# Attention scores of all 16 heads per key block in four 32-row strips, with biases and residual in a new order

## What was changed

A unit is now a key block with all 16 heads: three units a batch instead of six. The scores come from eight matmuls over four strips of 32 rows, against a block-diagonal q of two heads (224 columns), and fill four PSUM banks, one for each strip; there is one such set of four banks instead of two pairs. Heads of the first two banks go the way of the old kind A, those of the other two the way of kind B. The negated maxima are taken in two instructions, the others in one over both banks; DVE's subtraction and its sums run over all 896 columns of the second half, and one reciprocal serves all 16 heads. The next scores wait for the eight exponentials and the subtraction of the unit before. There are three buffers of exponentials (16 heads each) instead of four (8 heads each). The projections, DVE's bias additions, the residual, the second layer norm and POOL's work stand in a new order, and the transposes of the second layer norm come a batch later. The router's logits are computed untransposed, with the activations as weights and 8 columns moving, so that ACT's copies and PE's transposes of them are gone. The second stage is as it was.

```diff
-RT = 2
+RT = 4
 HR = HG // RT
 RW = P // RT
...
-        S = [bank[0:KR, 2 * k:2 * k + 2, 0:4 * TQ] for k in range(2)]
+        S = bank[0:KR, 0:RT, 0:4 * TQ]
...
+            def scores(b, kt):
+                n = KT * b + kt
                 if kt == 0:
+                    pe.wait_ge(qbd_ready, G * b + G)
+                    pe.wait_ge(k_sb, G * b + G)
+                wait(pe, expa_done, n)
+                wait(pe, sub_done, n)
+                for g in range(G):
+                    for r in range(RT):
+                        rows = slice(RW * r, RW * (r + 1))
+                        last = mm(S[:, r, g * HR * TQ:(g + 1) * HR * TQ], kT[b % 2][rows, g, kt * KR:(kt + 1) * KR],
+                                  qbd[b % 2][rows, g, :, :], start=True, stop=True, tile_position=(RW * r, 0))
+                last.then_inc(qk_done, 1)
...
+                if has(b):
+                    scores(b, 0)
+                if has(b - 1):
+                    values(b - 1, 1)
...
+                    wait(pe, x2_ready, b - 1)
+                    project_v(b, (2,), J[0])
+                if has(b - 3):
+                    turn_xn2(b - 3)
+                if has(nxt):
+                    project_k(nxt, 0)
...
+                if has(b):
+                    scores(b, 1)
+                if has(b - 1):
+                    values(b - 1, 2)
+                if has(nxt):
+                    project_k(nxt, 1)
+                    project_q(nxt)
...
+                if has(b):
+                    scores(b, 2)
+                    values(b, 0)
+                if has(nxt):
+                    pe.wait_ge(k_sb, G * nxt + 1)
+                    project_v(nxt, (0, 1), J[2])
...
+                if has(b - 1):
+                    project_o(b - 1)
...
+            def exps(b, kt):
+                n = KT * b + kt
+                wait(act, pv_done, n + 1 - PRING)
+                for h in range(HA):
+                    if h % 4 == 0:
+                        act.wait_ge(maxa_done, 2 * n + h // 4 + 1)
+                    last = nc.scalar.activation(prob[n % PRING][:, h, :], S[:, h // 4, (h % 4) * TQ:(h % 4 + 1) * TQ],
+                                                ACT.Exp, bias=mx[n % 2][:, h:h + 1], accum_out=zz[n % 2][:, h:h + 1])
+                last.then_inc(expa_done, 1)
+                act.wait_ge(sub_done, n + 1)
+                nc.scalar.activation(prob[n % PRING][:, HA:H, :], prob[n % PRING][:, HA:H, :], ACT.Exp).then_inc(expb_done, 1)
...
+                for r in range(2):
+                    nc.vector.tensor_reduce(m[:, r, :], heads[:, r, :, :], AX.X, ALU.max, negate=True).then_inc(maxa_done, 1)
+                nc.vector.tensor_reduce(m[:, 2:4, :], heads[:, 2:4, :, :], AX.X, ALU.max).then_inc(maxb_done, 1)
+                dve.wait_ge(maxb_done, n + 1)
+                wait(dve, pv_done, n + 1 - PRING)
+                nc.vector.tensor_tensor(prob[n % PRING][:, HA:H, :].rearrange("k (r h) q -> k r h q", r=2), heads[:, 2:4, :, :],
+                                        m[:, 2:4, :].unsqueeze(3).to_broadcast([KR, 2, 4, TQ]), ALU.subtract).then_inc(sub_done, 1)
...
+                if has(b):
+                    maximum(b, 0)
+                if has(b - 1):
+                    one_over_sum(b - 1, 2)
+                if has(b):
+                    add_bv(b, (2,), J[0])
+                if has(b - 2):
+                    variance(b - 2)
+                if has(b):
+                    maximum(b, 1)
+                    one_over_sum(b, 0)
+                if has(b - 1):
+                    pick_heads(b - 1)
...
+                if has(b):
+                    maximum(b, 2)
+                    one_over_sum(b, 1)
+                if has(b + 1):
+                    add_bv(b + 1, (0, 1), J[2])
+                if has(b - 1):
+                    residual(b - 1)
```

More of the change, by code:

```diff
@@ L32 @@
 KT, KR = 3, 125
-UNITS = G * KT
-KIND = "ABABAB"
+PAIRS = B * KT
+HA = 8
 NE, FF = 8, 1024
@@ L45 @@
 EPS = 1e-5
-RING = 4
+PRING, VRING = 3, 2
 def columns(*parts):
@@ L128, in build @@
         qbd = [late.take(P, G, HR, TQ) for _ in range(2)]
-        prob = [late.take(KR, HG, TQ) for _ in range(RING)]
+        prob = [late.take(KR, H, TQ) for _ in range(PRING)]
+        vs = [late.take(KR, H, D) for _ in range(VRING)]
         qs = [late.take(P, G, TQ) for _ in range(2)]
@@ L139, in build @@
         xnT = early.take(P, EC, TQ)
-        vs = [early.take(KR, P) for _ in range(RING)]
         bvb = early.take(KR, E)
@@ L143, in build @@
         b2b = early.take(TQ, E)
-        mx = [early.take(KR, HG) for _ in range(2)]
-        zz = [early.take(KR, HG) for _ in range(2)]
-        rz = [early.take(KR, HG) for _ in range(2)]
+        mx = [early.take(KR, H) for _ in range(2)]
+        zz = [early.take(KR, H) for _ in range(2)]
+        rz = [early.take(KR, H) for _ in range(2)]
         st1, mv1 = early.take(TQ, B, 6), early.take(TQ, B, 2)
@@ L200, in build @@
         XTp, Yp = bank[:, 6, :], [bank[:, 7, :], bank[:, 5, :]]
-        in_ctx, in_xn = late.whole[:, ctx_at:ctx_at + 2 * EC * TK], work[:, 0:2 * E]
-        LOGITS = [(4 * k, 4, in_ctx[0:NE, 4 * k * TQ:4 * (k + 1) * TQ], J[1 - k % 2]) for k in range(3)]
-        LOGITS += [(B - 4, 3, in_xn[0:NE, 0:3 * TQ], bank[:, 0, :]), (B - 1, 1, in_xn[0:NE, 3 * TQ:4 * TQ], bank[:, 1, :])]
+        LG = J[2][0:TQ, 0:B * NE]
         cst_in, gates_in, small_in = sem("cst_in"), sem("gates_in"), sem("small_in")
@@ L237, in build, with has, phase1 @@
         comb1, comb2, out_stored = sem("comb1"), sem("comb2"), sem("out_stored")
[L239 to L260, removed]
+        def has(b, lo=0, hi=B - 1):
+            return lo <= b <= hi
+        def phase1(step):
+            for b in range(-1, B + 3):
+                step(b)
         def tiles_loop(engine, tile_step):
@@ L407, in values @@
[L407 to L417, removed]
@@ new lines, in scores, with values @@
+                last.then_inc(qk_done, 1)
+            def values(b, kt):
+                n = KT * b + kt
+                pe.wait_ge(expa_done, n + 1)
+                pe.wait_ge(expb_done, n + 1)
+                pe.wait_ge(vs_ready, n + 1)
+                if kt == 0:
+                    wait(pe, oT_ready, b)
+                for g in range(G):
+                    for j in range(RT):
+                        first = g * HG + j * HR
+                        last = mm(O[32 * j:32 * j + 32, g * HR * TQ:(g + 1) * HR * TQ],
+                                  vs[n % VRING][:, first:first + HR, :].rearrange("k h d -> k (h d)"),
+                                  prob[n % PRING][:, (j * G + g) * HR:(j * G + g + 1) * HR, :], start=(kt == 0 and g == 0), stop=(kt == KT - 1),
+                                  tile_position=(0, 32 * j), skip_group_check=True)
+                last.then_inc(pv_done, 1)
@@ new lines, in turn_x, with turn_xn2 @@
+            def turn_x(b):
+                pe.wait_ge(xn_ready, b + 1)
+                if b == 0:
+                    pe.wait_ge(cst_in, 16)
+                wait(pe, qs_sb, b)
+                for c in range(EC):
+                    last = nc.tensor.transpose(J[1][:, c * TQ:(c + 1) * TQ], xn[b % 2][:, c * P:(c + 1) * P], ident[0:TQ, 0:TQ])
+                last.then_inc(xnT_ps, 1)
+            def turn_xn2(b):
+                pe.wait_ge(xn2_ready, b + 1)
+                pe.wait_ge(xnT_sb, min(b + 5, B))
+                if b + 5 > B:
+                    wait(pe, xn2T_sb, b)
+                for c in range(EC):
+                    last = nc.tensor.transpose(J[1][:, c * TQ:(c + 1) * TQ], xn2[b % 2][:, c * P:(c + 1) * P], ident[0:TQ, 0:TQ])
+                last.then_inc(xn2T_ps, 1)
@@ new lines, in project_k, with project_v @@
+            def project_k(b, g):
+                pe.wait_ge(ctx_in[b % 2], (b // 2 + 1) * 16)
+                if b == 0:
+                    pe.wait_ge(wkv_in, 16)
+                wait(pe, v_sb, 2 * b - 1 + g)
+                for c in range(EC):
+                    last = mm(J[2 - 2 * g][:, 0:TK], wkv_s[:, c, g * P:(g + 1) * P], ctx_s[b % 2][:, c, :],
+                              start=(c == 0), stop=(c == EC - 1))
+                last.then_inc(k_ps, 1)
+            def project_v(b, tiles, at):
+                for kt in tiles:
+                    for c in range(EC):
+                        last = mm(at[0:KR, (kt - tiles[0]) * E:(kt - tiles[0] + 1) * E], ctx_s[b % 2][:, c, kt * KR:(kt + 1) * KR],
+                                  wkv_s[:, c, E:2 * E], start=(c == 0), stop=(c == EC - 1))
+                last.then_inc(v_ps, 1)
@@ new lines, in project_q, with project_o @@
+            def project_q(b):
+                if b == 0:
+                    pe.wait_ge(wq_in, 16)
+                pe.wait_ge(xnT_sb, b + 1)
+                wait(pe, xn2T_sb, b - 3)
+                for g in range(G):
+                    for c in range(EC):
+                        last = mm(J[1][:, g * TQ:(g + 1) * TQ], wq_s[:, c, g * P:(g + 1) * P], xnT[:, c, :],
```

(176 more changed lines are left out.)

330 lines of the change are left out of this document (48 added, 282 removed).

## What the kernel has to compute

```python
q = (layernorm(x) @ Wq + bq)          # (16, 16 heads, 112, 16)
k, v = split(ctx @ Wkv + bkv)         # (16, 16 heads, 375, 16)
scores = einsum('bhqd,bhkd->bhqk', q, k) / math.sqrt(16)
attn = softmax(scores, axis=2)        # over the 112 queries
out = einsum('bhqk,bhkd->bhqd', attn, v)
x = x + tanh(g_xattn) * (out @ Wo + bo)
# layernorm(x) -> router (8 experts, top 2) + shared expert, gelu, width 1024
x = x + tanh(g_ffn) * (shared(layernorm(x)) + sum_of_2_experts(layernorm(x)))
```

## Where the time went without the edit

| | before |
| --- | --- |
| time, median of 3 (lowest to highest) | 693.54 us (692.83 to 695.02) |
| the profiled execution: time / span in the trace | 693.38 us / 691.3 us |
| busy over the span: PE, DVE, ACT, POOL | 94%, 46%, 48%, 29% |
| granted clock of PE, mean | 0.99 of full speed |

### Its profile

The page is one execution under the profiler, slowest core; times in us unless marked ns, Lnnn a source line. Parts: engine busy times, 40 slices in busy tenths (PEclk is TensorE's granted clock), DMA queues, the critical chain, the costliest instruction groups (busy, mean ns, idle before and its releaser), DMA issues.

```text
span 691.3 us, 13135 instructions
## 1 busy us (share of the span) xinstructions
PE 646.8 (94%) x4043; PEld 473.6 (69%) x4044; DVE 314.5 (46%) x579; ACT 334.8 (48%) x1302; POOL 202.4 (29%) x281
## 2 busy tenths in 40 slices
PE   4989999999999999979997999999999999999997
PEld 3444444444444444426895999999999999998996
DVE  1898888999988898885200000000000000000072
ACT  2577777777777777763130433334333333342230
POOL 2334544444444444431673000000000000001771
PEclk9999999999999999998999899999999999999999
DMA  8413921111111110005465455554655545540352
GB/s 214 115 68 136 307 80 45 45 45 45 46 45 46 45 45 22 2 14 186 140 185 205 154 204 167 176 195 160 205 173 167 199 167 190 182 152 30 94 153 66
DMA packets 40299, 84.97 MB, mean 123 GB/s; under 512 B 5365, under 2 KB 26562, under 8 KB 35650
## 3 DMA queue, kind: packets, MB, share of 16 engines
q1 hardware_dynamic: 36384, 76.76, 33.7%
q0 software_dynamic: 3072, 7.34, 3.4%
q10 hardware_dynamic: 802, 0.36, 0.2%
HBM read 67.93 MB, written 16.52 MB: 122 GB/s over the span
## 4 chain that ended last, share of the span: by engine, by line
PE 66%; POOL 9%; DVE 9%; ACT 7%; issue 7%; DMA 3%; POOLq 0%; SPq 0%; ACTq 0%; DVEq 0%
PE bank L612 18%; PE bank L625 17%; PE bank L403 9%; ACT W L684 6%; PE bank L456 6%; DVE work L807 5%; POOL slots_d L1069 4%; POOL W L1075 4%; PE bank L414 4%; PE bank L505 4%; PE bank L498 2%; PE bank L603 1%; DMA W<-in_wkv 1%; PE bank L575 1%; PE bank L442 1%
## 5 line engine op out<-in xcount | busy, mean ns | idle before, releaser
L684 ACT ACTIVATE W<-bank,work 125x112 f32<-125x112 f32 x384 | 130.1, 369 | 13.4 <-DVE work L807 11.6
L612 PE MATMUL bank<-work,W 128*128 128x128 f32 x1120 | 133.2, 278 | 0.0
L612 PEld LDWEIGHTS bank<-work,W 128*128 128x128 f32 x1120 | 130.4, 195 | 0.1
L956 DVE TENSOR_TENSOR work<-bank,b_s 128x256 f32<-128x256 f32 x35 | 14.8, 424 | 246.8 <-PE bank L625 246.8
L625 PE MATMUL bank<-W,work 128*128 x560 | 126.5, 379 | 0.0
L754 ACT ACTIVATE work<-bank,b_s 128x128 f32<-128x128 f32 x280 | 80.0, 368 | 76.3 <-PE bank L612 76.3
L403 PE MATMUL bank<-W 64*125 64x448 f32 x384 | 97.9, 585 | 16.6 <-ACT W L684 16.3
L625 PEld LDWEIGHTS bank<-W,work 128*128 128x128 f32 x560 | 103.8, 190 | 12.7
L1075 POOL DMA_INDIRECT W<-y_d,slot_i x32 | 31.1, 973 | 274.9 <-DMA y_d<-work 265.4
L807 DVE TENSOR_REDUCE work<-bank 125x8 f32<-125x896 f32 x96 | 102.9, 1072 | 12.7 <-PE bank L403 12.2
L684 ACT ACTIVATION_READ_ACCUMULATOR W<-bank,work 125x1 f32 x384 | 85.3, 222 | 0.0
(11 more groups left out here) (105 smaller groups left out, 633.6 us busy)
## 6 DMA issues: line engine op xcount, KB each, us to landing
W<-in_w SPq DMA_DIRECT2D x35, 1024.0 KB, 4.7
W<-in_w SPq DMA_DIRECT2D x32, 256.0 KB, 3.4
W<-in_ctxT SPq DMA_DIRECT2D x16, 375.0 KB, 2.9
slots_d<-W SPq DMA_DIRECT2D x1, 4480.0 KB, 17.8
work<-slots_d SPq DMA_DIRECT2D x35, 128.0 KB, 2.0
y_d<-work SPq DMA_DIRECT2D x35, 128.0 KB, 1.7
WS<-in_ws SPq DMA_DIRECT2D x4, 512.0 KB, 6.2
xall<-in_x SPq DMA_DIRECT2D x4, 448.0 KB, 12.8
```

The costliest lines, as they stand in the source:

```text
L612: last = mm(Hp[par][:, f // 4, (f % 4) * P:(f % 4 + 1) * P], W1[par][:, c * FF + f * P:c * FF + (f + 1) * P], xT[par][:, c, :], start=(c = ...
L684: last = nc.scalar.activation(prob[ring(s.par, u)][:, hh, :], S[u % 2][:, hh // 4, (hh % 4) * TQ:(hh % 4 + 1) * TQ], ACT.Exp, bias=mx[u % ...
```

## Expected

PE and DVE taking turns was said to bound the attention stage, with DVE setting the pace afterwards. Sixteen batches give 26 us, the logits perhaps 1, the second stage nothing: 693.5 - 27 = 666.5 us, range 657 to 683.

## On the chip

The kernel now needs 2.4% less time.

| | before | after |
| --- | --- | --- |
| time, median (lowest to highest) | 694.16 us (692.83 to 695.02), 4 runs | 677.0 us (674.96 to 680.51), 4 runs |
| the profiled execution: time / span | 693.38 / 691.3 us | 680.51 / 678.4 us |
| busy over the span: PE, DVE, ACT, POOL | 94%, 46%, 48%, 29% | 90%, 46%, 48%, 28% |
| granted clock of PE, mean | 0.99 | 0.967 |

The ratio is 0.9761, with a 95% interval of 0.9734 to 0.9788: 2.4% faster. The profiled execution is the slowest of the four. The two at 680.51 and 678.9 us had a mean clock of 0.967 and 0.969, the two at 675.1 and 674.96 us one of 0.977 and 0.974.

A forecast was written before the change was run, and what follows sets the result against it.

The forecast's parts named there:

- DVE becomes the engine that sets the pace: Attention stage: DVE needs 15.9 us a batch, PE about 14; with waits 16.4 us a batch, 1.65 less.
- The extra cost of starting one reduction more per key block: DVE in the attention stage: three more reductions start per batch, at about 0.1 us each by estimate.
- A milder risk: Attention stage: a stall in the new order, DVE reaching an addition before PE has its operand; no size given.
- Four row strips run side by side: Score matmuls on PE: 16 records take about 1.1 us per key block; 6.1 us a batch become 3.3.
- The strongest rival: Score strips not side by side: 16 records 3 us, batch 19.8, kernel about 721 us; chance of any slowdown over 0.3%: 0.07.
- The loop over the single set of score banks: Attention stage: scores, half a maximum, eight exponentials and handing over take 4.6 us, under DVE's 5.3 us per key block.
- Sixteen batches give 26 us.: Whole attention stage: 1.65 us less in each of sixteen batches gives 26 us.
- The shorter way to the logits may give 1 us.: End of the attention stage: a shorter way to the router logits may give 1 us.
- The share of the strips: Attention stage: four strips take work from PE, whose need falls from 16.8 to about 14 us a batch.

The follow-up runs named there:

- the kernel with both edits: Changed kernel with router logits spread over the batches and extra matmuls in PE's idle time at the start and the end: 673.9 us, ratio 0.9681.

## Looking back

### Why the prediction was right, and where it missed

The forecast was 666.5 us with a range of 657 to 683; the kernel went from 694.16 to 677.0 us. Direction and range hold, the gain is 17 us where 27 were expected.

What held:

- **DVE becomes the engine that sets the pace, at 16.4 us a batch.** Measured 16.33, from 18.05. DVE is busy 15.85 us of it (15.9 predicted), PE 13.72 (about 14). The extra cost of starting one reduction more per key block, put at 0.1 us by an estimate that no row gives, is 0.07: two half maxima take 1.14 us, one over both halves 1.08. With the maximum of one DVE instruction taken over half its columns, 0.47 us less per key block, the kernel ran in 660.25 us and a batch in 15.39. This is the main cause of the measured gain: PE is out of DVE's way, DVE's waits for PE, 4.7 us in 50 before and 2.4 of them for scores, are gone, and 13 batches became 22 us shorter. A milder risk named by the prediction, that DVE in the new order reaches an addition before PE has its operand, did not come true; it is the old order that had such waits, 0.77 us a batch.
- **Four row strips run side by side.** The strongest rival, that they don't, put a key block's 16 score records at 3 us and the kernel at 721. They take 1.04 us (1.1 predicted), at 373 ns for one record. The Trainium skill says that they can on its page "TensorEngine Tiling (Array Packing)", section "Key Properties": different tiles can load weights and multiply in parallel. The trace agrees, with 65 ns of busy PE for each record.
- **The loop over the single set of score banks stays hidden.** With one set of banks, the next scores wait until the exponentials and the subtraction have read the last ones. Scores, half a maximum, eight exponentials and back to scores were put at 4.6 us against DVE's 5.3 us per key block. DVE waits for no score in the steady part.

What missed:

- **"Sixteen batches give 26 us."** Only the 13 between batch 2 and batch 15 gave it, 22.0 us. The sum multiplied a steady period by all batches and took the start and the end of the stage as they were. Each became longer instead: the way from batch 0 to batch 2 by 1.0 us (where two shorter batches would have saved 3.5), batch 15 by 2.4, and the way from the last subtraction to the first scatter by 6.6.
- **"The shorter way to the logits may give 1 us."** It was the other way round. The router logits were made cheaper for ACT and dearer for PE: two blocks of 24 matmul records with 8 columns each, ahead of the last scores and of an output projection on which DVE's last sums wait. At half clock a block takes 4.65 us. With the logits spread over the batches the kernel took 673.51 us, the last batch 11.0 us instead of 13.8, and the stage's end 28.9 us instead of 33.0. With the blocks in place but at full clock (2.52 us each) the last batch took 11.0 us as well, so it is the blocks and the half clock together that cost it.
- **What was not in the sum at all: an engine taken off the limit can lose its clock.** PE busy 84% in the steady part kept its granted clock of 1.00. At the start, where PE waits for exponentials and for scaled V up to 2.8 us at a time, and in the last batch, where it waits about 1.1 us several times, it fell to 0.50 (1.2 GHz). Before 320 us the slow stretches add up to 41 us, against 6.8 before. With extra matmuls in PE's idle time 3.4 us of slow clock were left at the start in place of 10.2, and the way from batch 0 to batch 2 took 34.1 us in place of 37.6; 0.6 of these 3.5 us were lost again in batch 2, and the kernel with the logits spread, whose start is the same program without extra matmuls, took 35.8 us with 6.8 us of slow clock. Batch 15 went from 13.8 to 11.0 us with the logits blocks still in it. Total: 673.41 us, with an interval that overlaps that of the changed kernel a little (ratios 0.966 to 0.9744 against 0.9734 to 0.9788). At the end the clock's price is seen in one wait: the small matmuls that rank the rows stand behind 32 records of the shared expert, which took 9.19 us in place of 6.32, and DVE waited 2.81 us for them in place of 0.30. That is 2.5 of the 6.6 us; in a run where extra matmuls had brought the clock back to full by then, the 32 records took 6.30 us and the wait was 0.30 us again. In the Trainium skill, "TensorE: Matmul & The Clock Gate", section "Part 1: The HAM clock gate", it reads "the default state is throttled, and activity releases the throttle"; the start's trace with and without extra matmuls agrees.
- **The share of the strips.** The prediction gave the whole gain to the time that four strips take off PE. With two strips of 64 rows put back in the new order the kernel took 684.64 us and a batch 17.03. So merging two units into one and the new order bring 1.02 us of a batch, the strips 0.70. The prediction named only scores and exponentials as what DVE and PE wait for; DVE also waited 0.77 us a batch for V's projection and for the batch's attention output, and with two strips in the new order both waits are gone. A part on PE's side is seen too: the same eight records of 448 columns take 1.77 us in one block, 2.04 in two. The Trainium skill's page "TensorEngine Tiling (Array Packing)" says, in "Key Properties", that changing the tiling mode drains TensorE. Half as many blocks mean fewer such changes, which fits the 0.27 us, but no run here took the mode changes away by themselves.

How far each part of the 10 us between forecast and result counts is settled only roughly, since the stretches above are from the slowest of the changed kernel's four executions, 3.5 us over its median. Logits spread and the start filled together gave 671.33 us. Extra matmuls at the end, on top of that, gave 673.9 us: they were stretched by the very clock that they were to hold up. Of the 4.8 us from 671.33 down to the forecast some belongs to an end that is still 29.6 us long (26.4 before), at half clock from 274 to 301 us. Of these 3.2 us, 1.5 are the longer wait for the ranks, 1.77 us in place of 0.30, behind the shared expert's records at partly half clock; for the other 1.7 the clock and the pipeline that is one batch deeper were not separated.

### What to carry to other kernels

Cost a steady loop by its busiest engine, but cost its first and last turns by themselves: work that was free behind another engine stands on the path once there is no next batch to hide it, and a block placed "in the last batch, where PE has time" may sit ahead of what everyone waits for. After taking work off TensorE, look at the granted clock in the stretches where it now idles; a gain in its work can come back as a factor of two on what is left. Splitting a change by putting one part back is worth a run even when the batch time agrees with the forecast: here two parts shared the gain, and the forecast had named one.

### What the runs showed of the hardware that was not expected

Matmuls with the activations as weights and only 8 columns moving take 4.65 us for 24 records at half clock, 0.19 us each, and 2.52 us at full clock, so that 48 of them cost PE 9.3 us here. Extra matmuls held the clock up only in part. In the kernel with both edits 23 of 64 columns at the start, nine of them in the wait that was 2.8 us long, kept it full until 55 us; 26 at the end only put its fall off (to 284 us, from 274 without them, and for 17.1 us instead of 27.3), and the end still took 32.3 us with them and 29.6 without. Taking the maxima of one bank's four heads for the next bank's heads as well, which a softmax allows as long as nothing overflows, took 17 us off (677.0 to 660.25), more than the 13 batches alone account for (12.6 us).
